# First-place one-hots of a tile's last sixteen pairs: from VectorE to two ScalarE passes

## The chip, the core and the metric

The kernel runs on one core of one Trainium2 chip. The metric is the device time of one execution in microseconds: the median of the kernel's runs, three of them here. Engines are called TensorE (PE in the profile, PEld for its weight loads), VectorE (DVE), ScalarE (ACT), GpSimd (POOL) and SyncE (SP).

## What is computed

The reference takes 64 images of 96 x 96 with 3 channels and makes 36 tokens of 256 numbers from each, 2304 tokens in all. A patch embedding, a scan block and an MLP follow, and then an expert layer of product keys, in which this change lies:

```
q = x @ w_q, normed over all tokens; split in two halves of 8 heads
sim = q . keys                      (64 keys for each half and head)
sx, ix = top_k(sim[0], 8); sy, iy = top_k(sim[1], 8)
scores, pk = top_k(sx + sy over all 64 pairs, 8)
indices = ix * 64 + iy of those 8   (4096 experts, 64 picks a token)
h = gelu_new(x . down_embed[indices]) * softmax(scores)
out = sum over picks of h * up_embed[indices]
```

## The kernel before

The expert stage gathers nothing. For every token it forms the activations against all 4096 experts, multiplies them by a dense map of pick weights, and multiplies that by the whole up table. Tokens go in 18 tiles (T) of 128, two tiles (r = 0, 1) to a block (i = 0 to 8). Experts are numbered as 128 first places (EA) times 32 second places (EB).

The map of weights of a tile comes out of TensorE as a product of one-hots. Per token pair there are two one-hot arrays: `hot_a` (which of 128 first places a pick has, L1594) and `hot_b` (which of 32 second places, times its weight in two f16 parts, L1593, L1598, L1599). `spread` (L1115 to L1130) multiplies them on TensorE in four units (u) of 16 pairs each, into two PSUM banks a unit. VectorE's `products` (L1608) multiply a bank by the activations, eight chunks to a tile, into a ring of six slots; ScalarE casts a slot to f16 (`product_parts`, L794), GpSimd forms the rest (`product_rests`, L643) and frees the slot; `up` (L1138) multiplies both by the up table on TensorE.

For the picks, TensorE makes similarities (`sim`, L1078 and L1095), ScalarE copies them out of PSUM bank 6 (`copy_sims`, L773), VectorE picks the best keys and pairs (L1514 to L1558), GpSimd makes exponentials and weights (L607 to L627), TensorE turns picks and weights (`turn_picks`, L1111), again through bank 6, and ScalarE copies the turned ones out (`copy_turned`, L758 and L763). VectorE's `hots` (L1574 to L1599) makes the one-hots of the tile from that copy.

The activations of the next block are made in 16 pieces q (`down_piece`, L1009, twelve matmuls a piece), alternating between PSUM banks 0 and 1; ScalarE's `gelus` (L785) empty them. A down piece q waits for gelu q - 2.

There is no planner: the order on every engine is written out by hand, in program order, with semaphores between engines. `block_of_two` exists once per engine. On TensorE it runs: spread of tile 2i with up products of the block before between its units, similarities, up, spread of tile 2i+1 with the first down pieces of block i+1 between, the other down pieces, turn_picks, similarities. On ScalarE it follows that order with casts, copies and gelus. On VectorE: products, top keys, top pairs and hots, once for each tile. Block 0 has a start of its own, in which down pieces 5 to 9 of block 1 (`TURN_FIRST` to `PRE`) run on TensorE ahead of the first spread. The constants are:

```
FOLD_AT, SIM_AT, TURN_FIRST, GATE, LAST_SIM = 7, 14, 5, 8, 14
PRE, MID = 10, 13
```

SyncE only moves features and rows in and out; the change touches no DMA.

## Time and profile before

| what | us |
|---|---|
| median of three runs | 859.04 |
| lowest and highest run | 858.32, 859.36 |
| the profiled execution | 862.45 |
| its span, first to last instruction | 860.5 |

The mean granted TensorE clock of the profiled execution is 0.972 of full speed. The stages before the experts take the first 300 us or so of the span; the expert blocks fill the rest. Spans of the profile are read as busy times of engines, windows (busy time of each engine in a stretch), waits (who waited for whom), the chain that ended last, and timelines of one engine. A row's idle time in square brackets names the engine and line that ended it.

### The profile page before, as it was taken

How to read it: one execution, taken by the hardware profiler on the slowest of the kernel's cores; microseconds unless marked ns; L12 is line 12 of the kernel's file. 1: busy time of each engine (PE TensorE's matmuls, PEld its weight loads, DVE VectorE, ACT ScalarE, POOL GpSimd, SP SyncE). 2: the span in 40 equal slices, each digit the busy share in tenths (PEclk: the TensorE clock that was granted, in tenths of full speed). 3: DMA queues.
4: the chain of work that ended last, by engine and by line, in shares of the span. 5: the costliest groups of instructions: out<-in, count | busy, mean ns of one | idle time of the engine just before them, and what ended most of it. 6: DMA issues, size and time to landing. Idle time of an engine off the chain costs nothing.

```text
span 860.5 us, 23450 instructions
## 1 busy us (share of the span) xinstructions
PE 787.5 (92%) x9750; PEld 630.1 (73%) x9750; DVE 724.8 (84%) x2406; ACT 350.7 (41%) x571; POOL 541.2 (63%) x356
## 2 busy tenths in 40 slices
PE   7888999889998968875999999999999999999878
PEld 5655768747777846663887887888878878888767
DVE  3876796765898678999899999999999999999880
ACT  0374430364322224631356075363461752634530
POOL 0210521111422109899899899998998999989872
PEclk9999999999999979996999999999999999999999
DMA  8902004910011050000000000000000000000000
GB/s 344 364 8 99 19 37 190 352 52 1 18 39 55 2 207 13 3 2 13 26 4 15 26 3 15 27 13 19 12 14 26 3 14 27 14 14 3 14 15 14
DMA packets 14267, 45.97 MB, mean 53 GB/s; under 512 B 1872, under 2 KB 10704, under 8 KB 12624
## 3 DMA queue, kind: packets, MB, share of 16 engines
q1 hardware_dynamic: 13152, 44.05, 13.5%
q8 instruction: 77, 1.26, 0.6%
q10 hardware_dynamic: 1008, 0.42, 0.2%
q14 instruction: 30, 0.25, 0.1%
HBM read 33.19 MB, written 11.27 MB: 52 GB/s over the span
## 4 chain that ended last, share of the span: by engine, by line
PE 52%; DVE 39%; issue 4%; POOL 2%; ACT 2%; DMA 1%; DVEq 0%
PE ps L1138 21%; PE ps L1125 7%; PE ps L1009 6%; DVE arena L1594 5%; PE ps L958 5%; PE ps L938 4%; DVE top_i L1521 3%; PE ps L1095 3%; DVE arena L1326 3%; DVE arena L1307 2%; DVE top_v L1514 2%; DVE pick L1539 2%; DVE arena L1325 2%; DVE arena L1516 2%; PE ps L1038 2%
## 5 line engine op out<-in xcount | busy, mean ns | idle before, releaser
L1009 PE MATMUL ps<-arena 128*128 128x256 f16 x1728 | 201.2, 276 | 2.6 <-ACT arena L785 2.4
L1138 PE MATMUL ps<-arena 128*128 128x256 f16 x1728 | 200.5, 275 | 1.5 <-DVE arena L1617 1.5
L1009 PEld LDWEIGHTS ps<-arena 128*128 128x128 f16 x1728 | 168.7, 99 | 27.8 <-ACT arena L785 3.6
L1138 PEld LDWEIGHTS ps<-arena 128*128 128x128 f16 x1728 | 166.8, 98 | 26.1 <-issue 3.6
L610 POOL TENSOR_TENSOR exps<-row_exp,exps_in 128x56 f32<-128x56 f32 x18 | 166.9, 9274 | 1.4
L544 POOL TENSOR_TENSOR rstd<-var_eps,neg_half 128x3 f32<-128x3 f32 x24 | 23.0, 960 | 183.7 <-DVE var_eps L1301 183.5
L785 ACT ACTIVATE arena<-ps,act_scale 128x512 f32<-128x512 f32 x144 | 98.6, 686 | 82.9 <-PE ps L1009 81.8
L643 POOL TENSOR_TENSOR arena<-arena 128x512 f16<-128x512 f32 x96 | 130.4, 1394 | 0.5 <-ACT arena L794 0.5
L794 ACT ACTIVATE arena<-arena 128x512 f16<-128x512 f32 x96 | 68.9, 778 | 87.6 <-DVE arena L1608 87.2
L958 PE MATMUL ps<-arena 128*128 128x384 f16 x504 | 88.0, 334 | 9.7 <-DVE arena L1281 4.5
L1125 PEld LDWEIGHTS ps<-arena 64*128 64x128 f16 x4608 | 62.9, 93 | 36.1 <-DVE arena L1599 22.3
L1125 PE MATMUL ps<-arena 64*128 64x32 f16 x4608 | 70.3, 174 | 18.2 <-DVE arena L1599 16.0
L958 PEld LDWEIGHTS ps<-arena 128*128 128x128 f16 x504 | 49.7, 100 | 45.5 <-issue 6.1
L1594 DVE TENSOR_TENSOR arena<-iota_row,turned 128x8192 f16<-128x8192 f16 x18 | 80.6, 4478 | 0.6
L1608 DVE SCALAR_TENSOR_TENSOR arena<-arena,prod_scale,ps 128x512 f32<-128x512 f32 x96 | 67.3, 744 | 14.2 <-PE ps L1125 13.7
L974 PE MATMUL ps<-arena 128*128 128x256 f32 x288 | 64.3, 381 | 3.3 <-issue 1.9
L643 POOL TENSOR_TENSOR arena<-ring_more,arena 128x512 f16<-128x512 f32 x48 | 63.4, 1347 | 4.6 <-ACT arena L794 4.6
L773 ACT ACTIVATE arena<-ps,sim_out 128x512 f32<-128x512 f32 x36 | 24.7, 687 | 100.4 <-PE ps L1095 96.1
L974 PEld LDWEIGHTS ps<-arena 128*128 128x128 f32 x288 | 53.9, 190 | 11.7 <-issue 4.8
L938 PE MATMUL ps<-arena 128*128 128x256 f32 x216 | 52.2, 403 | 6.9 <-DVE arena L1338 3.6
L1521 DVE FIND_INDEX8 top_i<-top_v,arena 128x8 uint16<-128x64 f32 x288 | 56.2, 213 | 0.0
L1095 PE MATMUL ps<-w_sim,arena 128*128 128x512 f16 x216 | 55.1, 393 | 0.8 <-DVE arena L1491 0.8
(183 smaller groups left out, 1132.2 us busy)
## 6 DMA issues: line engine op xcount, KB each, us to landing
arena<-in_patches SPq DMA_DIRECT2D x4, 1152.0 KB, 12.6
arena<-in_up SPq DMA_DIRECT2D x1, 4096.0 KB, 26.7
up_parts_dram<-arena SPq DMA_DIRECT2D x1, 4096.0 KB, 11.2
arena<-in_down SPq DMA_DIRECT2D x1, 4096.0 KB, 13.9
arena<-up_parts_dram SPq DMA_DIRECT2D x1, 4096.0 KB, 12.3
arena<-in_patches SPq DMA_DIRECT2D x6, 384.0 KB, 12.3
resid_dram<-arena SPq DMA_DIRECT2D x6, 384.0 KB, 2.3
feat_dram<-arena SPq DMA_DIRECT2D x6, 384.0 KB, 2.8
```

What stands on the lines that cost most here:

```text
L610: pool.tensor_tensor(exps[:, :].rearrange("p (h k) -> p h k", h=HEADS)[:, :, 1:TOPK], row_exp[:, 0:HEADS * (TOPK - 1)].rearrange("p (h k) ...
L643: pool.tensor_tensor(act_parts[:, par, :, at:at + 16, 1], ring_slot(i, r, ch), act_parts[:, par, :, at:at + 16, 0], ALU.subtract).then_inc ...
L785: nc.scalar.activation(acts[:, par, 2 * q:2 * q + 2, :], ps[:, q % 2, :].rearrange("p (b n) -> p b n", b=2), ACT.Gelu_apprx_tanh, scale=ac ...
L938: ins = nc.tensor.matmul(row_slot(j), patches[:, k, j, c, :], w_tok[:, c, :], start=(c == 0), stop=(c == KC - 1))
L958: ins = nc.tensor.matmul(out_slot(OUT_USE[kind, k] + n), w[:, v, c, n * P:(n + 1) * P], cols[:, n_c % 2, x, c * BLK:(c + 1) * BLK], start= ...
L974: ins = nc.tensor.matmul(row_slot(j), hidden[:, n, j * P:(j + 1) * P], w_mlp2[:, n, :], start=(n == 0), stop=(n == HC - 1))
L1009: ins = nc.tensor.matmul(ps[:, q % 2, b * GT:(b + 1) * GT], down_parts[:, 2 * q + b, w, c * EA:(c + 1) * EA], parts[:, x, c * GT:(c + 1) * ...
L1095: ins = nc.tensor.matmul(ps[:, 6, :], parts[:, x, c * GT + r * P:c * GT + (r + 1) * P], w_sim[:, w, c, n * 512:(n + 1) * 512], start=(m == ...
L1125: ins = nc.tensor.matmul(ps[:, 2 + u % 2 * 2 + m, p * EB:(p + 1) * EB], hot_a[p0:p0 + PAIRS, tt, :], part[p0:p0 + PAIRS, tt, :], start=(n ...
L1138: ins = nc.tensor.matmul(ps[:, 7, r * DIM:(r + 1) * DIM], act_parts[:, par, b, r * P:(r + 1) * P, x], up_parts[:, b, w, :], start=(b == 0 ...
L1521: ins = V.max_index(top_i[:, h, :], top_v[:, h, :], sims[:, h * NKEYS:(h + 1) * NKEYS])
L1594: V.tensor_tensor(pairwise(hot_a), places_row(EA), of_pick(at_a, EA), ALU.is_equal)
```

## The change

L1594 makes the first-place one-hots of the first 48 pairs of a tile only. The last 16, those of the fourth spread unit, are made on ScalarE. `copy_turned` gets one more small copy per half, which puts the negated places of these 16 into a new tile, `minus_a`. `last_unit` then writes the absolute value of (place number - place) for one pair per instruction into `hot_a`, 128 columns each, and `last_unit_hots` turns eight pairs at once into rectified (1 - that), which is 1 at the place and 0 elsewhere. The constant 1 is the first column of `exps`, which nothing overwrites.

ScalarE runs these in four places. For tile 0: behind the similarity copies of tile 2 and ahead of gelus 5 to 9 of block 1. For odd tiles: behind the similarity copies of tile 2i+3. For the even tile 2i+2, where i is 1 or more: three pairs behind each of gelus 8, 9, 10 and 11, the last four behind the first half of the similarity copy, and both rectifying passes at the block's end. For tile 2: the first twelve behind gelu 13, the rest the same. TensorE gets one more wait, ahead of the fourth unit of each spread. ScalarE waits for its own copies and distances, and for the spread of the tile before.

```diff
--- before.py
+++ after.py
@@ -261,6 +261,7 @@
         wt_lo = sb("wt_lo", [P, PAIRS, 2], F16)
 
 
+        minus_a = sb("minus_a", [P, UNIT])
         ring_more = sb("ring_more", [P, RING_MORE, 512])
         ring = [ring_first[:, k, :] for k in range(RING - RING_MORE)] + [ring_more[:, k, :] for k in range(RING_MORE)]
 
@@ -410,6 +411,9 @@
         s_v = sem("picks_turned")
         s_tv = sem("turned_in_sbuf")
         s_vf = sem("turned_free")
+        s_na = sem("last_unit_places_ready")
+        s_far = sem("last_unit_distances_ready")
+        s_oha = sem("last_unit_onehots_ready")
         s_oh = sem("onehots_ready")
         s_g = sem("spread_ready")
         s_gf = sem("spread_multiplied")
@@ -760,9 +764,28 @@
                         ps[p0:p0 + PAIRS, 6, 0:3 * P].rearrange("p (c n) -> p c n", c=3)[:, :, p0:p0 + PAIRS]
                         .unsqueeze(3).to_broadcast([PAIRS, 3, PAIRS, 2]),
                         ACT.Copy).then_inc(s_tv, 1)
+                    nc.scalar.activation(minus_a[p0:p0 + PAIRS, :],
+                                         ps[p0:p0 + PAIRS, 6, p0 + PAIRS - UNIT:p0 + PAIRS],
+                                         ACT.Copy, scale=-1.0).then_inc(s_na, 1)
                     nc.scalar.activation(turned_w[p0:p0 + PAIRS, :],
                                          ps[p0:p0 + PAIRS, 6, 2 * P + p0:2 * P + p0 + PAIRS],
                                          ACT.Copy).then_inc(s_b6, 1)
+
+            def last_unit(T, first, end):
+
+                act.wait_ge(s_na, 2 * T + 2)
+                if T:
+                    act.wait_ge(s_g, 8 * T)
+                for n in range(first, end):
+                    nc.scalar.activation(hot_a[:, PAIRS - UNIT + n, :], iota_row[:, :], ACT.Abs,
+                                         bias=minus_a[:, n:n + 1]).then_inc(s_far, 1)
+
+            def last_unit_hots(T, n):
+
+                act.wait_ge(s_far, UNIT * T + UNIT // 2 * (n + 1))
+                at = PAIRS - UNIT + UNIT // 2 * n
+                part = hot_a[:, at:at + UNIT // 2, :].rearrange("p t n -> p (t n)")
+                nc.scalar.activation(part, part, ACT.Relu, bias=exps[:, 0:1], scale=-1.0).then_inc(s_oha, 1)
 
             def copy_sims(T, used, first=0, end=2):
 
@@ -820,6 +843,9 @@
             gelus(1, 1, 0, TURN_FIRST)
             copy_turned(0)
             copy_sims(2, True)
+            last_unit(0, 0, UNIT)
+            for n in range(2):
+                last_unit_hots(0, n)
             gelus(1, 1, TURN_FIRST, PRE)
 
             def block_of_two(i, par):
@@ -832,6 +858,9 @@
                     gelus(1, 1, PRE, MID)
                 if more:
                     copy_sims(2 * i + 3, True)
+                for n in range(2):
+                    last_unit(2 * i + 1, n * (UNIT // 2), (n + 1) * (UNIT // 2))
+                    last_unit_hots(2 * i + 1, n)
                 product_parts(i, par, 1, 0, 4)
                 if i and more:
                     gelus(i + 1, other, 0, 1)
@@ -845,13 +874,24 @@
                     gelus(i + 1, other, 4, GATE)
                 if more:
                     copy_turned(2 * i + 2)
-                    gelus(i + 1, other, GATE if i else MID, LAST_SIM)
+                    if i:
+                        for n in range(4):
+                            gelus(i + 1, other, GATE + n, GATE + n + 1)
+                            last_unit(2 * i + 2, 3 * n, 3 * n + 3)
+                        gelus(i + 1, other, GATE + 4, LAST_SIM)
+                    else:
+                        gelus(i + 1, other, MID, LAST_SIM)
+                        last_unit(2 * i + 2, 0, 12)
                 if i + 2 < NBLK:
                     copy_sims(2 * i + 4, True, 0, 1)
                 if more:
+                    last_unit(2 * i + 2, 12, UNIT)
                     gelus(i + 1, other, LAST_SIM, BQ)
                 if i + 2 < NBLK:
                     copy_sims(2 * i + 4, True, 1, 2)
+                if more:
+                    for n in range(2):
+                        last_unit_hots(2 * i + 2, n)
 
             for i in range(NBLK):
                 block_of_two(i, i % 2)
@@ -1116,6 +1156,8 @@
 
                 if u % 2 == 0:
                     pe.wait_ge(s_oh, 2 * (2 * i + r) + u // 2 + 1)
+                if u == 3:
+                    pe.wait_ge(s_oha, 2 * (2 * i + r) + 2)
                 pe.wait_ge(s_gf, (2 * i + r) * 8 + 2 * u + 2)
                 for p in range(UNIT):
                     tt = u * UNIT + p
@@ -1589,9 +1631,11 @@
                     return iota_row[:, 0:n].rearrange("p (n j) -> p n j", j=2).unsqueeze(1) \
                         .to_broadcast([P, PAIRS, n // 2, 2])
 
+                near = PAIRS - UNIT
                 b_hi, b_lo = pairwise(hot_b_hi), pairwise(hot_b_lo)
                 lk(V.tensor_tensor(b_lo, places_row(EB), of_pick(at_b, EB), ALU.is_equal))
-                V.tensor_tensor(pairwise(hot_a), places_row(EA), of_pick(at_a, EA), ALU.is_equal)
+                V.tensor_tensor(pairwise(hot_a)[:, 0:near], places_row(EA)[:, 0:near], of_pick(at_a, EA)[:, 0:near],
+                                ALU.is_equal)
                 wt_2, wt_2lo = of_pick(wt_hi, EB), of_pick(wt_lo[:, :, :], EB)
                 for p0 in range(0, PAIRS, PAIRS // 2):
                     half = slice(p0, p0 + PAIRS // 2)
```

## Rows read from the trace of the kernel before

**Rows 1.** The page, part 1: busy us, share of the span, instructions.
```profile
PE 787.5 (92%) x9750; PEld 630.1 (73%) x9750; DVE 724.8 (84%) x2406; ACT 350.7 (41%) x571; POOL 541.2 (63%) x356
```

**Rows 2.** Windows, two steady blocks: length; busy PE, PEld, DVE, ACT, POOL; PEclk, DMA.
```profile
465.34:522.91 57.57, 57.22 (x930) 47.25 (x930) 54.77 (x207) 27.26 (x46) 52.83 (x34) 1.00 0.06 16
...
695.58:753.13 57.55, 56.97 (x930) 47.16 (x930) 54.95 (x207) 27.40 (x46) 52.83 (x34) 1.00 0.06 16
```

**Rows 3.** Waits of TensorE, 460 to 756 us: total, times, longest.
```profile
PE ps L1125 <- DVE arena L1599: 2.4, 6, 0.6
```

**Rows 4.** Chain that ended last, in order of time, from 344 us: start, us.
```profile
344.35 6.55 PE ps L1009 x60
350.90 0.94 PE ps L1125 x64
```

**Rows 5.** Timeline of VectorE, first block: start, us, instruction, idle before.
```profile
351.89 2.72 DVE L1608 SCALAR_TENSOR_TENSOR arena<-arena,prod_scale,ps 128x512 f32<-128x512 f32 x4 [0.90 <-PE ps L1125]
...
381.55 2.81 DVE L1608 SCALAR_TENSOR_TENSOR arena<-arena,prod_scale,ps 128x512 f32<-128x512 f32 x4
```

**Rows 6.** Groups by form: busy us, mean ns of one | idle before.
```profile
L1594 DVE TENSOR_TENSOR arena<-iota_row,turned 128x8192 f16<-128x8192 f16 x18 | 80.6, 4478 | 0.6
...
L1593 DVE TENSOR_TENSOR arena<-iota_row,turned 128x2048 f16<-128x2048 f16 x18 | 23.0, 1278 | 0.0
...
L763 ACT ACTIVATE arena<-ps 64x64 f32<-64x64 f32 x36 | 7.4, 206 | 0.0
...
L779 ACT ACTIVATE arena<-feat 128x512 f16<-128x512 f32 x9 | 5.5, 620 | 0.0
...
L682 ACT ACTIVATE arena<-arena,ring_more 128x1024 f32<-128x1024 f32 x2 | 2.3, 1140 | 0.0
...
L688 ACT ACTIVATE arena<-arena 128x1024 f16<-128x1024 f32 x2 | 2.1, 1053 | 0.0
...
L785 ACT ACT_TABLE_LOAD x1 | 1.3, 1283 | 0.0
```

**Rows 7.** Timeline of ScalarE, ahead of the first block.
```profile
316.01 1.26 ACT L785 ACTIVATE arena<-ps,act_scale 128x512 f32<-128x512 f32 x2
...
344.38 0.69 ACT L773 ACTIVATE arena<-ps,sim_out 128x512 f32<-128x512 f32 x1 [1.85 <-PE ps L1095]
345.69 0.69 ACT L785 ACTIVATE arena<-ps,act_scale 128x512 f32<-128x512 f32 x1 [0.62 <-PE ps L1009]
```

**Rows 8.** Timeline of TensorE, after its two longest gaps of the first blocks.
```profile
392.51 0.61 PE L1078 MATMUL ps<-arena 128*128 128x512 bf16 x1 [6.92 <-POOL arena L635]
...
406.55 1.04 PE L1125 MATMUL ps<-arena 64*128 64x32 f16 x64 [5.27 <-DVE arena L1599]
```

**Rows 9.** Windows behind those gaps, columns as in rows 2 (PEclk third from last).
```profile
392.51:398.10 5.59, 5.59 (x20) 2.93 (x21) 5.34 (x32) 0.69 (x1) 4.29 (x2) 0.50 0.00 0
406.55:411.20 4.65, 4.65 (x141) 3.62 (x142) 3.77 (x6) 1.87 (x3) 4.40 (x6) 0.50 0.02 4
```

**Rows 10.** Timeline of GpSimd, first block and a steady one.
```profile
380.97 2.54 POOL L643 TENSOR_TENSOR arena<-arena 128x512 f16<-128x512 f32 x2
...
596.38 0.28 POOL L607 TENSOR_TENSOR exps_in<-score 128x56 f32<-128x56 f32 x1 [2.26 <-DVE spare L1218]
```

**Rows 11.** Timeline of ScalarE in a steady block.
```profile
541.06 0.69 ACT L773 ACTIVATE arena<-ps,sim_out 128x512 f32<-128x512 f32 x1 [6.06 <-PE ps L1095]
553.49 1.44 ACT L794 ACTIVATE arena<-arena 128x512 f16<-128x512 f32 x2 [11.75 <-DVE arena L1608]
...
567.93 0.69 ACT L785 ACTIVATE arena<-ps,act_scale 128x512 f32<-128x512 f32 x1
```

**Rows 12.** Timeline of TensorE in the same block, and the next block's first unit.
```profile
566.25 8.02 PE L1009 MATMUL ps<-arena 128*128 128x256 f16 x72
...
580.47 0.97 PE L1125 MATMUL ps<-arena 64*128 64x32 f16 x64 [0.55 <-DVE arena L1599]
```

**Rows 13.** Waits of TensorE, 756 us to the end.
```profile
PE ps L1125 <- DVE arena L1599: 6.5, 2, 3.4
```

## The prediction

> **What bounds the kernel now.** I read the page first, then the windows of single blocks, the waits, and the chain. TensorE is busy for 92% of the span and VectorE for 84%, ScalarE for 41% [rows 1]. The change takes work from VectorE and gives it to ScalarE, so the averages invite a gain. The windows correct that: a steady block of two tiles lasts 57.55 us, of which TensorE is busy 57.0 to 57.2, VectorE 54.8 to 55.0, GpSimd 52.8 and ScalarE 27.3 [rows 2]. VectorE ends last only by a little: over six blocks TensorE waits for the one-hots (L1599) 2.4 us in all, 0.40 a block [rows 3]. A faster VectorE can return 0.40 us a block there and no more, since TensorE's own work then sets the period.
>
> The place that matters is the start of the expert stage. There the chain runs through TensorE's down products q = 5 to 9 of block 1 (60 matmuls from 344.35), on to the first spread at 350.90 [rows 4] and to VectorE's products at 351.89, before which VectorE had been idle for 0.90 us on TensorE [rows 5]. So TensorE ends last here, not the one-hots of tile 0. VectorE then carries the chain almost alone until block 1.
>
> **What the change removes.** L1594 makes 8192 elements per partition in 4.478 us, L1593 makes 2048 in 1.278 [rows 6]; the slope, (4.478 - 1.278)/6144 = 0.521 ns, makes a quarter of L1594 worth 1.07 us, 18 times. What follows asks for each of these whether it ends last.
>
> **What it adds, and its price.** ScalarE gets per tile two negated copies of 64x16, sixteen Abs of 128x128 and two Relu of 128x1024. ScalarE instructions overlap: two gelus of 0.686 took 1.26, a pitch of 0.574, so 0.11 is hidden [rows 7]. The copies are nearest to L763 (64x64, 206 ns): together 0.4 us [rows 6]. For the Abs, 512 and 1024 columns without a pointer operand took 620 and 1053 ns (L779, L688): 0.846 ns a column and 187 ns fixed; a pointer operand adds 1140 - 1053 = 87 ns (L682). So an Abs lasts 187 + 108 + 87 = 382 ns and has a pitch of about 0.28. It has no row of its own: the ends are 0.20 (L763's length, half the columns and no pointer) and 0.39 (no overlap). I take 0.28, because every pair of rows overlaps. Relu is L682's form, 1.14, pitch 1.05. Sum: 0.4 + 4.5 + 2.2 = 7.1 us per tile, some 14.2 per block on top of 27.3: ScalarE does not become the bound by its total, only by its order. The Relus' wait for ScalarE's own distances drains its pipe once a half, 0.1 at most, inside these ends. No DMA is moved.
>
> The Trainium skill ("ScalarE: Activation LUTs", section on what ACT_TABLE_LOAD costs) gives 280 ns + 0.833 ns a column with a pointer and an overlap of 93 ns, as an estimate 0.294 a pitch; the sum by it would be 0.2 us longer at the start. The same page's rules for kernel authors say that relu-like work belongs on VectorE, because it is faster there. Row and rule agree on the price (1.07 against 7.1 us a tile), which by engine time would be a loss of 6 us a tile, or 108 in all; the windows disagree with that sum, as ScalarE has 30 us free a block.
>
> **Start of the stage.** The Abs and Relu of tile 0 stand behind the second copy of the similarities and ahead of gelu 5. That copy started at 344.38 [rows 7]; the negated copies make it 344.78, so the first Abs starts at 345.35. With 4.5 + 2.2 us, gelu 5 starts at 352.05 instead of 345.69 and ends at 352.75. Down piece 7 writes gelu 5's bank: it starts at 352.8 instead of 344.35 + 2 x 1.31 = 346.97 (60 matmuls in 6.55, five pieces). That is 5.9 us late, after a TensorE gap of about 5.5 us. After gaps of 6.92 and 5.27 us [rows 8] the granted clock was 0.50, that is 1.2 GHz, for 5.59 and 4.65 us [rows 9]. The remaining 36 matmuls then lose half of some 5.2 us: 2.6 more. D, the delay of the first spread, is 8.5 us. Its ends: 4.4 (pitch 0.20, full clock) and 11.5 (pitch 0.39, all 36 matmuls at half).
>
> Nothing covers D: TensorE, GpSimd's rests and VectorE's products all follow that spread. In block 0 the tile-1 gain of 1.07 does not come through: products 6 and 7 of that tile reuse the ring slots of chunks 0 and 1, which GpSimd releases at about 382.2 and 383.5 [rows 10], while VectorE runs products 4 to 7 from 381.55 to 384.36 [rows 5]; product 7 already starts within 0.1 us of its release. GpSimd's chain started before those one-hots and doesn't move. The tile-2 gain does come through, as TensorE waits 5.27 us for it [rows 8]: -1.1.
>
> **Steady blocks.** For odd tiles the new work stands where ScalarE idles: behind the copy at 541.06 and ahead of the cast at 553.49, with 11.75 us idle [rows 11]. 6.7 us fit, and the wait in front of the fourth spread unit finds it done: cost nothing, and up to 6.7 a tile if the cover went. For even tiles three Abs stand between gelus 8, 9, 10, 11 and 12. Gelu 8 starts at 567.93 [rows 11], and TensorE fills a bank every 1.31 us from 566.25 on [rows 12]. Now gelu 8 starts at 568.33 and the pitch is 0.57 + 3 x 0.28 = 1.41: gelu 11 starts at 572.56, ends at 573.25, and down piece 13 starts at 573.3 instead of 566.25 + 5 x 1.31 = 572.80. S, TensorE's new stall, is 0.5 (0.2 at pitch 0.20, 1.5 at 0.39). TensorE reaches the next block at 579.92 + 0.5 = 580.4; before, it started at 580.47 behind a wait of 0.55 [rows 12]. So the freed wait is spent on gelus. Six blocks: 6 x (0.5 - 0.40) = +0.6. The four Abs behind the similarity copy come after gelu 13 and ahead of gelu 14, whose bank nothing needs soon. The Relus end near 583.3, 2.9 us into the spread. TensorE's new wait stands in front of the fourth unit; three units of 0.97 [rows 12] are 2.9 us by themselves, and up products stand between them: no wait, and up to 2.2 us if it were. The casts behind the Relus were due after one unit and one product, 580.4 + 0.97 + 0.7 = 582.1, so they and GpSimd's rests come up to 1.2 late, which fits in GpSimd's 2.26 idle ahead of its next exponentials [rows 10].
>
> **End.** TensorE waits 6.5 us for the one-hots of tiles 16 and 17, in two waits up to 3.4 [rows 13]. Both shrink by 1.07: -2.1. The last tile's Abs run while ScalarE is idle.
>
> **Sum.** 8.5 - 1.1 + 0.6 - 2.1 = +5.9 us. The profiled execution has a span of 860.5 and a time of 862.45, 3.4 above the median of the runs; I put the same difference on both: 868.4 for it, and 859.04 + 5.9 = 864.9 for the median. Own range of this case: +2.5 to +10.
>
> **Rivals.**
> - Faster: the fixed part of a ScalarE instruction hides wholly behind its predecessor. An Abs then costs its columns, 0.11, a Relu 0.87: 3.5 us ahead of gelu 5, D = 2.7, S = 0. Sum 2.7 - 1.1 - 2.4 - 2.1 = -2.9: 856.1. It decides from D = 4.4 down, where D falls under the gains. For it: they do overlap. Against: only by 0.11 where a pair is shown. 0.12.
> - No change: pitch 0.20 and the clock stays up after the gap: 4.4 - 1.1 - 1.2 - 2.1 = 0: 859.0. Against: the clock fell after both gaps of this size. 0.13.
> - More of it: no overlap. 11.5 - 1.1 + 6 x 1.1 - 2.1 = +14.9: 873.9. 0.14.
> - The Abs and Relu force activation-table loads. The trace shows one load of 1.283 us ahead of the gelus and none where copies stand between them, but no Abs or Relu [rows 6]. Two loads for each of five groups would be 12.8 us a block, about +90: 0.02. The Trainium skill ("ScalarE: Activation LUTs", section on table sets) says that the cheap functions, abs and relu among them, are in every set; by that rule no load comes.
>
> **Numbers.** The forecast has 0.59, so slower has 0.59 + 0.14 + 0.02 = 0.75. About 0.2%, 1.7 us, is what a measurement of this kernel can tell from no change. The range leaves out the faster case and half of the costliest: 858.6 to 871.0.
>
> **What would show it.** Right: the first spread near 359 instead of 350.8, TensorE idle for some 5.5 us before it and a granted clock of 0.5 behind; L1594's successor at 3.36 us; Abs near 0.38; steady blocks of 57.5 to 57.8 without a wait for one-hots, the wait now on gelus (L785); waits of 2.3 and about 2 us at the end. Wrong: the first spread before 355, or steady blocks under 57.2 us.

## The result, and the profile after

The changed kernel is slower by about what a measurement can just tell from no change: ratio 1.0034, 95% interval 1.0021 to 1.0047, medians 862.92 against 859.2 us over six runs each (the ratio leaves one disturbed run of 877.41 out). On 859.2 us the interval is +1.8 to +4.0 us. The forecast was +5.9, with a range of +2.5 to +10. The sign was right, the size was twice too large, and +2.9 lies just inside the range; the interval reaches below it.

The two profiled executions part before anything that the change touches. At 292.83 us (TensorE's L1048; in after L1088, at 291.52) after is already 1.31 us ahead. Another 1.60 come between 316 and 325 us, where the same 60 matmuls take 8.32 us in before and 6.72 in after: from 316 to 320 us the granted clock is 0.50 in before and 1.00 in after (windows of before, then of after, columns as in [rows 2]).

```profile
316.00:320.00 4.00, 3.25 (x16) 2.32 (x17) 3.81 (x32) 1.75 (x4) 0.00 (x0) 0.50 0.00 0
```

```profile
316.00:320.00 4.00, 4.00 (x39) 3.58 (x37) 3.97 (x36) 1.81 (x3) 0.00 (x0) 1.00 0.00 0
```

So the first transposes of the picks, which the change leaves as they were, stand 2.92 us apart (timeline of TensorE, before, then after), and every comparison of the two corrects for that:

```profile
338.05 0.49 PE L1111 MATMUL ps<-ident,picks 128*128 128x128 f32 x3
```

```profile
335.13 0.49 PE L1151 MATMUL ps<-ident,picks 128*128 128x128 f32 x3
```

The lines have moved: L1009, L1125, L1138 are now L1049, L1167, L1180 (TensorE); L785, L773, L794 are L808, L796, L817 (ScalarE); L1593, L1594, L1599, L1608 are L1636, L1637, L1643, L1652 and L1516, L1525 are L1558, L1567 (VectorE); L622, L643 are L626, L647 (GpSimd). The page of after, part 1, against [rows 1]:

```profile
PE 786.5 (91%) x9750; PEld 626.9 (73%) x9750; DVE 701.8 (82%) x2406; ACT 469.4 (55%) x931; POOL 522.6 (61%) x356
```

ScalarE has 119 us more, VectorE 23 less. GpSimd, which the change does not touch, has 19 less. The groups of after, by form, against [rows 6]:

```profile
L780 ACT ACTIVATE arena<-iota_row,minus_a 128x128 f16<-128x128 f16 x288 | 89.6, 389 | 0.0
...
L1637 DVE TENSOR_TENSOR arena<-iota_row,turned 128x6144 f16<-128x6144 f16 x18 | 61.4, 3412 | 0.6
...
L788 ACT ACTIVATE arena<-arena,exps 128x1024 f16<-128x1024 f16 x36 | 40.3, 1143 | 0.6
...
L626 POOL TENSOR_TENSOR exps_in<-exps 128x32 f32<-128x32 f32 x18 | 10.7, 593 | 1.4
...
L767 ACT ACTIVATE minus_a<-ps 64x16 f32<-64x16 f32 x36 | 6.0, 166 | 0.0
```

The row that surprises is L626, a GpSimd add of 32 elements. The same add in the kernel before:

```profile
L622 POOL TENSOR_TENSOR exps_in<-exps 128x32 f32<-128x32 f32 x18 | 29.0, 1610 | 1.4
```

It fell by 1.02 us, 18 times: 18.3 of the 18.6 us that GpSimd lost. At the start of the expert stage, ScalarE's timeline of after shows the new work ahead of gelu 5 (348.93), against [rows 7]:

```profile
341.60 0.69 ACT L796 ACTIVATE arena<-ps,sim_out 128x512 f32<-128x512 f32 x1 [1.85 <-PE ps L1135]
342.18 4.77 ACT L780 ACTIVATE arena<-iota_row,minus_a 128x128 f16<-128x128 f16 x16
346.85 2.17 ACT L788 ACTIVATE arena<-arena,exps 128x1024 f16<-128x1024 f16 x2
348.93 1.24 ACT L808 ACTIVATE arena<-ps,act_scale 128x512 f32<-128x512 f32 x2
```

TensorE's timeline of after shows what waits for it:

```profile
341.40 2.78 PE L1049 MATMUL ps<-arena 128*128 128x256 f16 x24
349.66 6.88 PE L1049 MATMUL ps<-arena 128*128 128x256 f16 x36 [5.48 <-ACT arena L808]
356.47 1.77 PE L1167 MATMUL ps<-arena 64*128 64x32 f16 x128
```

Windows of after behind that gap (columns as in [rows 2], PEclk third from last):

```profile
349.66:351.00 1.34, 1.34 (x7) 0.97 (x8) 0.00 (x0) 0.51 (x1) 0.00 (x0) 0.50 0.00 0
351.00:353.00 2.00, 2.00 (x11) 1.42 (x10) 0.00 (x0) 0.56 (x1) 0.00 (x0) 0.50 0.03 8
353.00:356.50 3.50, 3.50 (x24) 2.48 (x23) 0.00 (x0) 0.81 (x2) 0.00 (x0) 0.66 0.00 0
356.50:360.00 3.50, 3.13 (x196) 2.84 (x195) 2.47 (x4) 2.37 (x4) 0.84 (x1) 1.00 0.02 5
```

Half clock (1.2 GHz) for most of the 36 matmuls. They take 6.88 us; at the 0.109 of a matmul in [rows 4] (6.55/60) it would be 3.93. The first spread starts at 356.47 instead of 350.83, with the offset 8.56 us later. What became of that delay (starts of a tile's first spread unit; the last column is after less before plus 2.92):

| where | before | after | later by |
|---|---|---|---|
| tile 0 | 350.83 | 356.47 | 8.56 |
| tile 1 | 377.72 | 382.27 | 7.47 |
| tile 2 | 406.55 | 409.00 | 5.37 |
| tile 3, first of six steady blocks | 436.62 | 438.74 | 5.04 |
| tile 15, six blocks on | 781.73 | 783.29 | 4.48 |
| tile 16 | 810.48 | 810.45 | 2.89 |
| tile 17 | 830.26 | 829.13 | 1.79 |
| end of the span | 860.5 | 860.1 | 2.5 |

Block 0 gives back 3.2 us, six steady blocks 0.56 (345.11/6 = 57.52 a block before, 344.55/6 = 57.42 after), the end some 2. Before's six blocks lie between 57.35 and 57.57, after's between 57.06 and 58.26, so a difference of 0.1 or 0.2 a block between kernels that have the new work says little. TensorE's waits of after from 756 us on, against [rows 13]:

```profile
PE ps L1167 <- DVE arena L1643: 3.9, 2, 2.7
```

### The profile page after: what moved, and what is told of

Read it like the earlier page. It is cut to its first block, busy times and chain, and to the rows that moved or that the text cites. A ratio compares the mean times of both kernels' runs of the same rounds, so it can differ in the third digit from the quotient of the medians.

```text
span 860.1 us, 23883 instructions
## 1 busy us (share of the span) xinstructions
PE 786.5 (91%) x9750; PEld 626.9 (73%) x9750; DVE 701.8 (82%) x2406; ACT 469.4 (55%) x931; POOL 522.6 (61%) x356
## 4 chain that ended last, share of the span: by engine, by line
PE 67%; DVE 23%; issue 3%; ACT 3%; POOL 2%; DMA 1%; DVEq 0%; ACTq 0%
PE ps L1180 20%; PE ps L1049 19%; PE ps L1167 7%; PE ps L1135 5%; PE ps L998 5%; PE ps L978 4%; DVE arena L1368 3%; DVE arena L1349 2%; DVE arena L1637 2%; DVE arena L1367 2%; PE ps L1078 2%; DVE stats L1337 1%; DVE row_max L1444 1%; POOL rstd L548 1%; DVE top_i L1563 1%
## 5 line engine op out<-in xcount | busy, mean ns | idle before, releaser
L1049 PE MATMUL ps<-arena 128*128 128x256 f16 x1728 | 203.9, 276 | 8.5 <-ACT arena L808 8.1
L1180 PE MATMUL ps<-arena 128*128 128x256 f16 x1728 | 200.0, 275 | 2.1 <-DVE arena L1661 1.5
L1049 PEld LDWEIGHTS ps<-arena 128*128 128x128 f16 x1728 | 166.3, 99 | 38.6 <-ACT arena L808 14.5
L1180 PEld LDWEIGHTS ps<-arena 128*128 128x128 f16 x1728 | 166.9, 98 | 26.6 <-issue 3.1
L647 POOL TENSOR_TENSOR arena<-arena 128x512 f16<-128x512 f32 x96 | 129.0, 1380 | 21.2 <-ACT arena L817 21.2
L808 ACT ACTIVATE arena<-ps,act_scale 128x512 f32<-128x512 f32 x144 | 97.8, 682 | 54.6 <-PE ps L1049 52.4
L1652 DVE SCALAR_TENSOR_TENSOR arena<-arena,prod_scale,ps 128x512 f32<-128x512 f32 x96 | 67.4, 744 | 34.3 <-PE ps L1167 34.3
L780 ACT ACTIVATE arena<-iota_row,minus_a 128x128 f16<-128x128 f16 x288 | 89.6, 389 | 0.0
L817 ACT ACTIVATE arena<-arena 128x512 f16<-128x512 f32 x96 | 67.8, 772 | 32.6 <-DVE arena L1652 31.9
L1167 PEld LDWEIGHTS ps<-arena 64*128 64x128 f16 x4608 | 63.4, 93 | 29.5 <-issue 15.7
L1167 PE MATMUL ps<-arena 64*128 64x32 f16 x4608 | 70.8, 174 | 12.5 <-DVE arena L1643 9.2
L796 ACT ACTIVATE arena<-ps,sim_out 128x512 f32<-128x512 f32 x36 | 24.7, 687 | 93.0 <-PE ps L1135 88.7
L647 POOL TENSOR_TENSOR arena<-ring_more,arena 128x512 f16<-128x512 f32 x48 | 64.0, 1356 | 9.6 <-ACT arena L817 9.6
L1637 DVE TENSOR_TENSOR arena<-iota_row,turned 128x6144 f16<-128x6144 f16 x18 | 61.4, 3412 | 0.6
```

Of the source, the lines that this page charges most:

```text
L647: pool.tensor_tensor(act_parts[:, par, :, at:at + 16, 1], ring_slot(i, r, ch), act_parts[:, par, :, at:at + 16, 0], ALU.subtract).then_inc ...
L780: nc.scalar.activation(hot_a[:, PAIRS - UNIT + n, :], iota_row[:, :], ACT.Abs, bias=minus_a[:, n:n + 1]).then_inc(s_far, 1)
L808: nc.scalar.activation(acts[:, par, 2 * q:2 * q + 2, :], ps[:, q % 2, :].rearrange("p (b n) -> p b n", b=2), ACT.Gelu_apprx_tanh, scale=ac ...
L817: nc.scalar.activation(act_parts[:, par, :, at:at + 16, 0], ring_slot(i, r, ch), ACT.Copy).then_inc(s_hi, 1)
L1049: ins = nc.tensor.matmul(ps[:, q % 2, b * GT:(b + 1) * GT], down_parts[:, 2 * q + b, w, c * EA:(c + 1) * EA], parts[:, x, c * GT:(c + 1) * ...
L1167: ins = nc.tensor.matmul(ps[:, 2 + u % 2 * 2 + m, p * EB:(p + 1) * EB], hot_a[p0:p0 + PAIRS, tt, :], part[p0:p0 + PAIRS, tt, :], start=(n ...
```

## The experiments

After the result my theory was: the start costs 8.5 us, the gelus between which the Abs stand cost the steady blocks a stall, and what pays for both is more than VectorE's 1.07 us a tile. The rival was my forecast's bookkeeping, in which a steady block has 0.40 to gain. Periods below are, as in the table, six blocks divided by six. A ratio is taken against runs of the kernel before made beside the experiment's, and a difference in us is that ratio's.

**The start alone.** The kernel after, with all of tile 0's pairs on VectorE:

```diff
-            last_unit(0, 0, UNIT)
-            for n in range(2):
-                last_unit_hots(0, n)
...
-                near = PAIRS - UNIT
+                near = PAIRS - UNIT if T else PAIRS
```

> The changed kernel, but tile 0's sixteen pairs go back to VectorE and ScalarE does nothing for tile 0. Theory (the Abs and Relu of tile 0 hold up gelu 5 and with it the first spread by 8.5 us; everything else is a gain): the first spread stands where it stood before, VectorE's extra 1.07 us there is hidden behind TensorE's down pieces, and the rest keeps -3.2 in block 0, -0.6 in the steady blocks and -2.2 at the end: 6 us under the kernel before, about 853, 9 under the changed one. Rival (the loss comes from the Abs between the gelus of the steady blocks and from ScalarE's load, and the start is absorbed): no better than the changed kernel, about +3.

Ratio 0.9939 (0.9925 to 0.9953), median 854.0: 5.2 us faster than before, so tile 0's part alone costs some 8 us and turns a gain into a loss. The steady block stays at 57.39.

**The same work behind the gelus.**

```diff
             copy_sims(2, True)
+            gelus(1, 1, TURN_FIRST, PRE)
             last_unit(0, 0, UNIT)
             for n in range(2):
                 last_unit_hots(0, n)
-            gelus(1, 1, TURN_FIRST, PRE)
```

> The changed kernel, but tile 0's Abs and Relu stand behind gelus 5 to 9 instead of ahead of them. Theory: the first spread is on time and TensorE has no gap of 5 us ahead of it, but the fourth unit now waits for the Relus (about 3.6 us) and the casts behind them come 5.6 us late; VectorE's products 6 and 7 need their ring slots, so the start loses about 4.8 us instead of 8.5: 1 us under the kernel before, about 858. If only the order against the gelus mattered, it would equal the start on VectorE, about 853; if the start were absorbed, it would equal the changed kernel, about 862.5.

Ratio 0.9988 (0.9974 to 1.0001). The first spread no longer waits, but its fourth unit does (timeline of TensorE):

```profile
350.79 1.76 PE L1167 MATMUL ps<-arena 64*128 64x32 f16 x128
...
358.38 1.03 PE L1167 MATMUL ps<-arena 64*128 64x32 f16 x64 [4.01 <-ACT arena L788]
```

As expected, moving the work trades one wait for a shorter one: ScalarE's idle time between these gelus comes in pieces of 0.62 us, too short for the 6.9 us of Abs and Relus.

**The even tiles' order as well.** The first edit, and two Abs behind each of eight gelus instead of three behind four:

```diff
-                        for n in range(4):
+                        for n in range(LAST_SIM - GATE):
                             gelus(i + 1, other, GATE + n, GATE + n + 1)
-                            last_unit(2 * i + 2, 3 * n, 3 * n + 3)
-                        gelus(i + 1, other, GATE + 4, LAST_SIM)
+                            last_unit(2 * i + 2, 2 * n, 2 * n + 2)
...
-                    last_unit(2 * i + 2, 12, UNIT)
-                    gelus(i + 1, other, LAST_SIM, BQ)
+                    for n in range(BQ - LAST_SIM):
+                        gelus(i + 1, other, LAST_SIM + n, LAST_SIM + n + 1)
+                        last_unit(2 * i + 2, 12 + 2 * n, 14 + 2 * n)
```

> As e1, and the even tiles' Abs are spread two behind each of the eight gelus 8 to 15 instead of three behind four of them and four later. Theory (three Abs and a gelu, 1.45 us, are longer than the 1.31 us in which TensorE fills a bank, and cost it 0.37 us a block): two and a gelu, 1.17, are shorter, TensorE does not stall, a block takes 57.1 us instead of 57.5: six blocks by 0.37 is 2.2 us under e1, about 851. Rival (TensorE is held by something else in those pieces): the same as e1.

Ratio 0.991 (0.9894 to 0.9927), median 852.56, a block of 56.86: the best kernel of the study that computes the whole reference, and it beats both kernels. The stall is gone from the even tiles' down products. ScalarE and TensorE in a steady block of after (three Abs and a gelu take 1.45 us; a bank fills every 1.31):

```profile
570.97 0.97 ACT L780 ACTIVATE arena<-iota_row,minus_a 128x128 f16<-128x128 f16 x3
571.84 0.67 ACT L808 ACTIVATE arena<-ps,act_scale 128x512 f32<-128x512 f32 x1
572.41 0.97 ACT L780 ACTIVATE arena<-iota_row,minus_a 128x128 f16<-128x128 f16 x3
573.29 0.67 ACT L808 ACTIVATE arena<-ps,act_scale 128x512 f32<-128x512 f32 x1
```

```profile
568.56 8.39 PE L1049 MATMUL ps<-arena 128*128 128x256 f16 x72
```

and TensorE in the experiment, where the 72 matmuls are back at the 8.02 of [rows 12]:

```profile
561.90 8.02 PE L1046 MATMUL ps<-arena 128*128 128x256 f16 x72
```

**The gain without the cost.** The kernel before, with L1594 cut to 48 pairs from tile 1 on and nothing put in its place: the last 16 pairs' first-place one-hots of tiles 1 to 17 are left out and keep tile 0's.

```diff
-                V.tensor_tensor(pairwise(hot_a), places_row(EA), of_pick(at_a, EA), ALU.is_equal)
+                near = PAIRS - UNIT if T else PAIRS
+                V.tensor_tensor(pairwise(hot_a)[:, 0:near], places_row(EA)[:, 0:near], of_pick(at_a, EA)[:, 0:near],
+                                ALU.is_equal)
```

> The kernel before, with VectorE making the one-hots of 48 pairs only from tile 1 on; those of the last 16 pairs of later tiles are left out (they stay those of tile 0), and ScalarE has no new work. This is the gain without the cost. Theory: block 0 gives 3.2, the six steady blocks at most the 2.4 us that TensorE waited, the end 2.2: 7.8 us under the kernel before, about 851.4. A rival that takes VectorE for the bound of the steady blocks would have 1.07 in each of 18 tiles, 19 us under.

Ratio 0.9894 (0.9875 to 0.9913), median 851.25; a steady block 56.71, a gain of 0.81 where [rows 3] show 0.40. So half of what VectorE and GpSimd kept back in a block is in no row of waits. Some of it can be found. In before TensorE's transposes of the picks (L1111) start 0.82 us behind the start of the six up products ahead of them (583.03, 583.85), in the experiment 0.66 (577.43, 578.09). GpSimd's picks end at 583.76 in before, 0.09 ahead of the transposes: that is a wait of 0.16 which the timeline shows inside the products' length of 0.83, the same in both.

**The cost without the gain.** The kernel after, with VectorE making its first 16 pairs a second time, in an instruction that waits for the first:

```diff
-                V.tensor_tensor(pairwise(hot_a)[:, 0:near], places_row(EA)[:, 0:near], of_pick(at_a, EA)[:, 0:near],
+                lk(V.tensor_tensor(pairwise(hot_a)[:, 0:near], places_row(EA)[:, 0:near], of_pick(at_a, EA)[:, 0:near],
+                                   ALU.is_equal))
+                V.tensor_tensor(pairwise(hot_a)[:, 0:UNIT], places_row(EA)[:, 0:UNIT], of_pick(at_a, EA)[:, 0:UNIT],
```

> The changed kernel, but VectorE makes the first sixteen pairs of each tile a second time (2048 elements, 1.22 us and a drain), so that it is as long as before, and 0.2 to 0.3 longer: the cost without the gain. Theory: 8.5 us at the start; in the steady blocks the stall on gelus falls into the wait that TensorE has there anyway, so only VectorE's 0.27 a tile on the path remains, about 2.5 in all: 11 us over the kernel before, about 870. If the stalls on gelus added to the wait, 4 more, about 874. If the start were absorbed: about 862.

A miss: ratio 1.0063 (1.0041 to 1.0085), +5.4 us instead of +11. The start is as expected; without the shorter one-hots nothing is given back in block 0 (the first spreads of tiles 0 and 2 are both 8.5 us late). But the steady block fell to 57.34, below before, although VectorE's one-hots now take longer than before (3.36 + 1.22 us against 4.43). GpSimd's add is short here too, 0.72 us: it got in between the two instructions (the next one, L627, now takes 1.14 instead of 0.54). That turned the theory: what a steady block gains would be GpSimd's place in a line, not VectorE's length.

**Odd tiles only.** The kernel after, with the even tiles wholly on VectorE:

```diff
-                near = PAIRS - UNIT
+                near = PAIRS - UNIT if T % 2 else PAIRS
```

> The changed kernel for odd tiles only; even tiles, tile 0 among them, are made on VectorE as before. Theory (in the steady blocks the ring of waits runs through the one-hots of the even tile and the fourth unit of the odd one): the steady block stays at 57.5 us; only tile 1 in block 0 and tile 17 at the end come through, 1.07 each: 2.1 under the kernel before, about 857.5. Rival (each tile's one-hots count alike): half of what the start on VectorE gained or more, with steady blocks of 57.2 or less.

A miss: ratio 0.9925 (0.9911 to 0.994), -6.4 us instead of -2.1. I had held that the loop that sets the period runs through the even tile's one-hots, so that the odd tile's would return nothing; the block fell to 56.95, without a wait for one-hots, which is what the rival had (each tile's one-hots count alike). GpSimd's timeline shows the add short beside the cut one-hots (541.68 to 545.04) and long beside the whole ones (569.99 to 574.42):

```profile
544.57 0.58 POOL L626 TENSOR_TENSOR exps_in<-exps 128x32 f32<-128x32 f32 x1
...
572.75 1.78 POOL L626 TENSOR_TENSOR exps_in<-exps 128x32 f32<-128x32 f32 x1
```

**A seam in the kernel before.** Three kernels keep all 64 pairs on VectorE and give ScalarE nothing; they only cut L1594 into pieces. First into halves:

```diff
-                V.tensor_tensor(pairwise(hot_a), places_row(EA), of_pick(at_a, EA), ALU.is_equal)
+                for q in (slice(0, PAIRS // 2), slice(PAIRS // 2, PAIRS)):
+                    V.tensor_tensor(pairwise(hot_a)[:, q], places_row(EA)[:, q], of_pick(at_a, EA)[:, q], ALU.is_equal)
```

> The kernel before, with L1594 as two instructions of 32 pairs each. Theory (GpSimd's add L622 lasts 1.64 to 1.79 us in the steady blocks because it stands still until VectorE's one-hot instruction ends; with 6144 elements it lasted 0.58 to 0.71): it gets through between the two halves and falls to about 0.7 us or less in the tiles where it starts in the first half, and GpSimd's weights come about 1 us earlier; VectorE is 0.1 to 0.2 us longer a tile. The time: within 2 us of the kernel before. Rival: the add's length has to do with something else, and it stays at 1.7.

Ratio 1.0022 (1.0008 to 1.0037), +1.9 us, 57.67 a block, the add still 1.71 to 1.85. I read that as "instructions without a wait between them don't let GpSimd in". The trace allows another reading: the halves meet about 2.25 us after their start at 545.19, and the add is ready only at 548.09, when the second half is running.

```profile
545.19 4.49 DVE L1595 TENSOR_TENSOR arena<-iota_row,turned 128x4096 f16<-128x4096 f16 x2
```

```profile
548.09 1.71 POOL L622 TENSOR_TENSOR exps_in<-exps 128x32 f32<-128x32 f32 x1
```

So the next two put the seam at 48 pairs, 3.3 us after the start, with the second instruction waiting for the first and without:

```diff
-                V.tensor_tensor(pairwise(hot_a), places_row(EA), of_pick(at_a, EA), ALU.is_equal)
+                lk(V.tensor_tensor(pairwise(hot_a)[:, 0:48], places_row(EA)[:, 0:48],
+                                   of_pick(at_a, EA)[:, 0:48], ALU.is_equal))
+                V.tensor_tensor(pairwise(hot_a)[:, 48:PAIRS], places_row(EA)[:, 48:PAIRS],
+                                of_pick(at_a, EA)[:, 48:PAIRS], ALU.is_equal)
```

> The kernel before, with each tile's first-place one-hots as two VectorE instructions of 48 and 16 pairs, the second waiting for the first's semaphore: VectorE still writes all 64 pairs, and ScalarE does nothing new. Theory that what the change gains is GpSimd's place in the line: the GpSimd add (L622), ready while the one-hots run, gets in at the seam between the two, takes 0.3 to 0.8 us instead of 1.4 to 1.8, and the picks and all behind them are some 1.1 us earlier in each tile; the start is the start of before. Then a steady block falls from 57.52 us to about 56.8, near the 56.71 of the kernel whose VectorE makes only 48 pairs, and the time is 852 to 855 us. Rival, that the gain is VectorE's shorter instruction: the picks' add may fall, but the one-hots end no earlier, the steady block stays within 0.1 of 57.5 and the time is 859 to 860 us. Second rival, that neither alone does it: 57.2, 857 us.

> The same split at 48 pairs, without the wait between the two instructions. An earlier split at 32 pairs did not shorten the GpSimd add, but its seam lay about half a microsecond before that add was ready, so it left open whether a seam without a wait lets GpSimd in. If it does: as the linked split, the add takes 0.3 to 0.8 us, 852 to 855 us. If it takes VectorE's wait: the add stays at 1.6 to 1.9 us and the time is 860 to 863 us, as with the split at 32.

Ratios 0.9963 (0.9949 to 0.9976) and 0.996 (0.9945 to 0.9975), medians 855.84 and 855.72, blocks 57.11 and 56.99. The wait makes no difference; the place of the seam does. VectorE and GpSimd of the split without a wait:

```profile
540.65 3.36 DVE L1594 TENSOR_TENSOR arena<-iota_row,turned 128x6144 f16<-128x6144 f16 x1
543.93 1.27 DVE L1596 TENSOR_TENSOR arena<-iota_row,turned 128x2048 f16<-128x2048 f16 x1
```

```profile
543.55 0.57 POOL L622 TENSOR_TENSOR exps_in<-exps 128x32 f32<-128x32 f32 x1
544.20 1.08 POOL L623 TENSOR_TENSOR exps_in<-exps_in 128x16 f32<-128x16 f32 x1
```

L622 ends at 544.12, 0.11 behind the first piece; L623, 0.54 in before, ends at 545.28, 0.08 behind the second. VectorE's one-hots have become 0.2 us longer (3.36 + 1.27 against 4.43), and the kernel is still 3.4 us faster. The block gained 0.4 to 0.5, about half of the 1.0 that GpSimd gained in its two tiles; time and block lie between the reading in which GpSimd's place decides (56.8 a block, 852 to 855) and the one in which neither engine does alone (57.2, 857).

If L623 is held by the piece of 16, a second seam should free it. Three pieces in the kernel before, and three pieces for the even tiles of the kernel with the odd tiles only:

```diff
-                V.tensor_tensor(pairwise(hot_a), places_row(EA), of_pick(at_a, EA), ALU.is_equal)
+                for q in (slice(0, 48), slice(48, 56), slice(56, PAIRS)):
+                    V.tensor_tensor(pairwise(hot_a)[:, q], places_row(EA)[:, q], of_pick(at_a, EA)[:, q], ALU.is_equal)
```

> The kernel before, with each tile's first-place one-hots in three instructions of 48, 8 and 8 pairs, no wait between them and nothing new on ScalarE. In the split at 48 the first GpSimd add got in at the seam (0.64 us instead of 1.73), but the second (L623) was then held by the piece of 16 pairs and took 1.08 to 1.14 us instead of 0.54, so GpSimd gained some 0.5 us a tile and a steady block 0.41 to 0.53 us. Theory that GpSimd's place decides, and that a steady block gets about half of what GpSimd's two tiles gain: here the second add gets in at the second seam, at 0.55 to 0.8 us, GpSimd gains 0.8 to 1.0 us a tile, a steady block falls to 56.6 to 56.9 us, the time is 853.5 to 855.0 us. Rival, that the extra instructions cost VectorE what GpSimd gains: 57.0 to 57.2 a block, 855.5 to 857 us.

> ScalarE makes the last 16 pairs of the odd tiles alone (as in the kernel with the odd tiles only, 855.0 us and 56.95 us a block), and VectorE makes the even tiles' 64 pairs in three instructions of 48, 8 and 8. Theory of GpSimd's place: the even tiles' adds come free as well, the block falls to 56.6 to 56.8 us and the time is 853 to 854.5 us. Rival, VectorE's time: 57.0 us a block, 855 to 856 us.

L623 is back at 0.545 us in both. The blocks are 57.08 and 56.99, the ratios 0.996 (0.9944 to 0.9976) and 0.9938 (0.9916 to 0.9959): the rivals' figures. GpSimd gained 1.1 us a tile, as with the 48 pairs alone, and VectorE's pieces cost it: two of 0.72 each beside the 3.36, 0.37 longer than one instruction. TensorE's waits in the kernel of three pieces, 460 to 756 us:

```profile
PE ps L1125 <- DVE arena L1600: 1.1, 4, 0.3
```

So in the kernel of three pieces both count: what GpSimd gains comes through until the one-hots are late again. The other kernel has only 0.2 us of such waits, and what holds its block at 56.99 is not shown. No kernel came below 56.71 us a block, and the one that reached it shows no wait of TensorE there.

**The clock alone.** The kernel after, with 44 matmuls of no use into a free bank in the gap ahead of the first spread:

```diff
-            down(1, feat_parts[1], TURN_FIRST, PRE)
+            down(1, feat_parts[1], TURN_FIRST, TURN_FIRST + 2)
+            for k in range(44):
+                nc.tensor.matmul(ps[:, 7, 0:GT], down_parts[:, 0, 0, 0:EA], feat_parts[1][:, 0, 0:GT],
+                                 start=True, stop=True)
+            down(1, feat_parts[1], TURN_FIRST + 2, PRE)
```

> The changed kernel, with 44 matmuls of 128x256 into a PSUM bank that nothing reads yet, in TensorE's gap between down pieces 6 and 7 of block 1 (4.8 us of the 5.5). They change no result. Theory (of the 8.5 us at the start, 5.9 are the wait for gelu 5 and 2.6 the granted clock of 0.5 behind the gap): the clock stays at 1.00, pieces 7 to 9 take 3.9 instead of 6.9 us, and the first spread comes 2.6 to 2.9 us earlier: 0.5 over the kernel before, about 860. Rival (the 36 matmuls are slow for another reason, the gelus): no difference from the changed kernel, about 862.5.

The clock does what was expected (timeline of TensorE, then the window of the 36 matmuls):

```profile
344.52 4.97 PE L1204 MATMUL ps<-arena 128*128 128x256 f16 x44
350.16 4.11 PE L1049 MATMUL ps<-arena 128*128 128x256 f16 x36 [0.68 <-ACT arena L808]
```

```profile
350.16:354.20 4.04, 4.04 (x36) 3.45 (x38) 0.00 (x0) 1.90 (x3) 0.00 (x0) 1.00 0.00 0
```

The first spread is 2.76 us earlier than in after (the two executions start 0.49 apart). The time is a miss: ratio 1.0023 (1.001 to 1.0035), +2.0 where I expected +0.5, and 0.9 earlier than after at the end of the span; the intervals of the two ratios overlap. The gain shrinks to 1.82 at tile 1 and 0.79 at tile 2. VectorE's timeline, with the clock kept:

```profile
363.42 1.51 DVE L1562 TENSOR_TENSOR arena<-top_v 128x512 f32<-128x512 f32 x1
...
394.54 1.19 DVE L1571 CAST top_f<-top_i 128x64 f16<-128x64 uint16 x1
```

and in after:

```profile
365.25 0.72 DVE L1558 TENSOR_TENSOR arena<-top_v 128x512 f32<-128x512 f32 x1
...
395.86 0.17 DVE L1567 CAST top_f<-top_i 128x64 f16<-128x64 uint16 x1
```

The add and the cast run while GpSimd makes its rests (L647) and the lower parts of the features (L639), and take 0.79 and 1.02 us more when they meet one at the wrong moment: 0.79 of the first loss of 0.94, all but 0.01 of the second of 1.03. This cast is long in the traces of nine kernels, before among them, and short in five, with no pattern by what was changed. Part of what a start brings or costs in block 0 is thus a matter of how the two engines' instructions fall against each other.

## Why the prediction was right, and where it was wrong

**Start: right.** D, the delay of the first spread, was forecast at 8.5 and is 8.56. The sixteen Abs took 4.77 us (forecast 4.5), the Relus 2.17 (2.2), the gap is 5.48 (5.5), the half clock cost 6.88 - 3.93 = 2.95 (2.6; with the clock kept the same matmuls took 4.11, 2.77 less), and the clock was 0.50 as it was after the gaps of [rows 8]. The two rivals that needed a smaller D, by a fixed part that hides or by a clock that stays up, are out; so is the one without overlap: from the first Abs to the first Relu are 4.67 us, a pitch of 0.292, against a length of 0.389. From the figures of the Trainium skill ("ScalarE: Activation LUTs", section on what ACT_TABLE_LOAD costs) the pitch was estimated at 0.294, and the trace agrees. The groups of after have one table load at the gelus (L808), as before (L785), and none at the Abs or Relus: the rule of the Trainium skill on table sets (same page, section on table sets) held.

**Block 0: wrong.** Forecast -1.1, measured 8.56 - 5.37 = -3.2. The step that failed is "GpSimd's chain started before those one-hots and doesn't move". It had started, and it moved all the same. Timelines of VectorE and GpSimd, before and then after:

```profile
371.86 4.42 DVE L1594 TENSOR_TENSOR arena<-iota_row,turned 128x8192 f16<-128x8192 f16 x1
...
375.01 1.39 POOL L622 TENSOR_TENSOR exps_in<-exps 128x32 f32<-128x32 f32 x1
```

```profile
377.47 3.36 DVE L1637 TENSOR_TENSOR arena<-iota_row,turned 128x6144 f16<-128x6144 f16 x1
...
380.62 0.32 POOL L626 TENSOR_TENSOR exps_in<-exps 128x32 f32<-128x32 f32 x1
```

The add of 32 elements does not end before VectorE's one-hots do: in before at 376.40 against 376.28 (371.86 + 4.42), in a steady tile at 579.14 against 579.02. Cut the one-hots and GpSimd is 1.07 us earlier, with all its later work: its first rests of tile 1 start at 385.51 instead of 380.97, 7.46 late with the offset where the start was 8.56 late. So the tile-1 gain of 1.07 did come through, the slots' releases with it, and the tile-2 gain as forecast. The last 1.02 is luck: the cast that took 1.19 us in before (at 391.32) and 0.17 in after, as above. The Trainium skill has the rule ("SBUF — State Buffer", section "Who interferes with whom"): a VectorE instruction with two inputs in SBUF and a GpSimd instruction that reads SBUF exclude each other, and the later one stands still until the first is done. These rows agree. GpSimd's exponentials (L610, last section) do not: beside them VectorE's one-hots keep their length, and there the measurement decides. The long row of a small add was in the profile of before, and I did not ask why it was long.

**Steady blocks: wrong in both terms, and in the sign of their sum.** Forecast 6 x (0.5 - 0.40) = +0.6, measured -0.56. "A faster VectorE can return 0.40 us a block there and no more" failed: the gain alone is 0.81 (57.52 to 56.71), since the row of waits leaves out what TensorE waited elsewhere. TensorE's busy 57.0 to 57.2 of [rows 2], which the prediction took for its own work, is longer than that kernel's whole block, so waits are inside it; 0.16 us of them were found, above. S, TensorE's new stall on the gelus, was named rightly; it shows in no row of waits but in the down products, 8.39 - 8.02 = 0.37 in every block, against the forecast 0.5. All told the new work costs 57.42 - 56.71 = 0.71 a block. The rest is uneven: after's longest block, from 553.51, has 58.26 us, and VectorE's add of 512 elements takes 1.73 us there (at 592.45, beside GpSimd's rests) where it takes 0.69 in the same place of the other five. Two of the six blocks are under the 57.2 that the prediction named as a sign of being wrong. With the Abs spread over more gelus the block went from 57.42 to 56.86: the 0.37 is gone, and 0.19 of what is uneven.

**End: right in its sum.** Forecast -2.1; from 4.48 at the last steady block to 2.5 at the end it is -2.0. The parts fell out otherwise: the two waits went from 3.38 and 3.13 to 1.22 and 2.67, 2.6 less where 2 x 1.07 were forecast, and behind tile 17's first spread 0.7 was lost again (1.79 late there, 2.5 at the end).

**Sum.** 8.56 - 3.2 - 0.3 - 0.6 - 2.0 = +2.5 (the 0.3 lies between tile 2 and the first of the six blocks), against the forecast 5.9 and the measured +2.9 (1.8 to 4.0). The mechanism that decides the sign, ScalarE's order ahead of gelu 5, was the forecast one, and taking it away alone gives a faster kernel. What was mis-sized is what the cut one-hots return, and 1.0 of the miss in block 0 is the luck of one cast. The 868.4 forecast for the profiled execution did not come (861.86): it carried along what before's execution had over its median, and 2.92 us of that execution, ahead of the first spread, did not come again.

**Open.** Not separated: how much of the 0.81 a block is GpSimd's 2.1 us and how much VectorE's 2.1. The split kernels show that GpSimd alone returns 0.4 to 0.5, the three pieces that VectorE's length counts too. That 56.7 is what TensorE's own work takes was not tested. Why single blocks of the kernels with the new work are longer was followed up for one block only.

## What to carry to other kernels

When a row of a trace is several times longer than its size asks for, find out which instruction of another engine ends with it before costing a change of either. A free engine is free by the place, not by the block: the same Abs cost no wait behind the odd tiles' copies, some 0.4 to 0.6 us a block between the wrong gelus and 8.5 us ahead of one gelu that TensorE needs. And where a short instruction of GpSimd stands behind a long one of VectorE, a seam at the right moment may return part of what moving the work would: here 3.4 us, against the 7.7 of the best order on ScalarE, for 0.2 us of VectorE a tile.

## What the runs showed of the hardware

- A GpSimd add is held until a VectorE one-hot instruction ends, and ends 0.08 to 0.12 us after it: 1.61 us on the mean in before, 0.59 in after. It gets in at a seam between two VectorE instructions, with a wait between them or without (0.64 us in both), if it is ready then.
- The other way round, VectorE's add of 512 elements took between 0.69 and 1.73 us in after (up to 1.82 in before) and its cast of 64 between 0.17 and 1.19, beside GpSimd's rests and feature parts.
- GpSimd's long instruction (L610, 9.27 us) holds nothing of the kind: VectorE's one-hots of 2048 elements run beside it at 1.217 us on the mean, and L1594 starts beside it and takes 4.425 (means from 430 to 780 us). VectorE's add of 512 takes 0.69 beside it (in after, at 329.04).
- A wait of 0.16 us of TensorE, for GpSimd's picks, was in no row of waits: the products ahead of it are shown with 0.83 us, with and without it.
- 44 matmuls of no use in a gap kept the granted clock at 1.00; without them it was 0.50, then 0.66 behind the gap.
